# A DLRM top tower on one core: the gram of each 256 rows in eight batches instead of four

**Profile.** How to read it: one execution, slowest core, us unless ns; L and a number is a source line. 1 busy time by engine, 2 the same in 40 slices (tenths; PEclk the granted TensorE clock), 3 DMA queues, 4 the chain that set the end, 5 groups by cost and what they waited for, 6 DMA issues and landing times.

```text
span 409.9 us, 13077 instructions
## 1 busy us (share of the span) xinstructions
PE 381.4 (93%) x5388; PEld 349.7 (85%) x5388; DVE 287.5 (70%) x1205; ACT 162.5 (40%) x311; POOL 273.2 (67%) x274
## 2 busy tenths in 40 slices
PE   2865987999999999999999999999999999998987
PEld 2865776998999899988999899989999899988865
DVE  2999998997998469953998199847995499303200
ACT  3745653543543244323632254314532353322221
POOL 5888888777777777777777777777777777100200
PEclk9989889999999999999999999999999999999999
DMA  4545614111342333122412241133312211110100
GB/s 92 151 140 159 207 19 122 28 30 36 72 104 55 71 84 80 29 56 55 124 28 42 66 126 28 30 76 76 81 30 57 46 27 30 28 34 4 45 11 1
DMA packets 21402, 26.43 MB, mean 64 GB/s; under 512 B 9825, under 2 KB 14145, under 8 KB 20465
## 3 DMA queue, kind: packets, MB, share of 16 engines
q0 software_dynamic: 8384, 8.60, 13.2%
q1 hardware_dynamic: 12816, 16.93, 12.3%
q10 hardware_dynamic: 144, 0.07, 0.1%
HBM read 21.30 MB, written 0.07 MB: 52 GB/s over the span
## 4 chain that ended last, share of the span: by engine, by line
PE 80%; POOL 12%; issue 3%; SPq 2%; DMA 1%; ACT 1%; DVE 1%; POOLq 0%; DVEq 0%
PE turn_ps L383 42%; PE mlp_ps L412 12%; POOL rows L316 10%; PE gram_ps L400 8%; PE mlp_ps L422 6%; PE mlp_ps L354 5%; PE mlp_ps L357 3%; POOL split_sb L303 2%; PE mlp_ps L429 2%; SPq L213 1%; PE gram_ps L436 1%; SPq L279 0%; DMA index<-ids 0%; DMA pairs<-dense 0%; DMA pairs<-folded 0%
## 5 line engine op out<-in xcount | busy, mean ns | idle before, releaser
L316 POOL DMA_INDIRECT rows<-tbl,index x256 | 259.9, 1015 | 79.0 <-issue 68.9
L628 DVE TENSOR_SCALAR onehot<-place,codes_sb 125x256 bf16<-125x256 f16 x1136 | 245.1, 307 | 8.2 <-PE turn_ps L383 4.3
L383 PE MATMUL turn_ps<-split_sb,onehot 125*128 125x192 bf16 x2272 | 209.9, 249 | 13.0 <-POOL split_sb L303 12.1
L383 PEld LDWEIGHTS turn_ps<-split_sb,onehot 125*128 125x128 bf16 x2272 | 190.2, 99 | 19.1 <-POOL split_sb L303 13.7
L519 ACT CAST parts<-turn_ps 128x384 bf16<-128x384 f32 x128 | 61.4, 479 | 123.5 <-PE turn_ps L383 122.7
L606 DVE COPY y_room<-mlp_ps 1x256 f32<-1x256 f32 x8 | 5.0, 628 | 78.7 <-PE mlp_ps L429 78.7
L412 PE MATMUL mlp_ps<-pairs,w_sb 128*128 128x256 f32 x256 | 56.9, 380 | 1.0 <-DMA pairs<-dense 1.0
L412 PEld LDWEIGHTS mlp_ps<-pairs,w_sb 128*128 128x128 f32 x256 | 48.0, 190 | 7.8 <-DMA pairs<-dense 1.5
L496 ACT COPY emb_t<-mlp_ps 128x512 f32<-128x512 f32 x58 | 34.0, 586 | 14.1 <-PE mlp_ps L354 11.0
L400 PE MATMUL gram_ps<-emb_t 64*64 64x64 f32 x2048 | 37.4, 221 | 1.7 <-issue 1.0
L400 PEld LDWEIGHTS gram_ps<-emb_t 64*64 64x64 f32 x2048 | 33.2, 134 | 6.6 <-issue 6.6
(11 more groups left out here) (39 smaller groups left out, 129.1 us busy)
## 6 DMA issues: line engine op xcount, KB each, us to landing
place<-ids_scratch SPq DMA_DIRECT2D x6, 1000.0 KB
rows<-tbl,index POOLq DMA_INDIRECT x256, 2.8
pairs<-folded SPq DMA_DIRECT2D x122, 32.0 KB
emb_t<-tbl SPq DMA_DIRECT2D x8, 250.0 KB
folded<-tbl SPq DMA_DIRECT2D x5, 312.5 KB
w_sb<-w SPq DMA_DIRECT2D x1, 1024.0 KB
y_room<-tbl SPq DMA_DIRECT2D x2, 312.5 KB
w_sb<-w SPq DMA_DIRECT2D x1, 512.0 KB
```

The costliest lines, as they stand in the source:

```text
L316: nc.gpsimd.indirect_dma_start(rows[:, s % 2, slot - UNITS, t, :], None, tables[f][:, :], bass.IndirectOffsetOnAxis(index[:, s, t, f:f + 1 ...
L383: last = nc.tensor.matmul(turn_ps[:, n % 2].rearrange("p k b -> p (k b)")[:, t * PARTS * DIM:(t + 1) * PARTS * DIM], onehot[:, n % RING, c ...
L628: last = nc.vector.tensor_scalar(onehot[:, n % RING, c, :], place[:, parity, u, :], codes_sb[:, CODE_AT[SPAN[u]] + c:CODE_AT[SPAN[u]] + c ...
```

**Timings so far.**

- time, median of 3: 410.57 us (410.45 to 411.05)
- the profiled execution: its time, its span: 411.67 us, 409.9 us
- TensorE matmul busy: 381.4 us, 93% of the span
- VectorE busy: 287.5 us, 70%
- GpSimd busy: 273.2 us, 67%
- ScalarE busy: 162.5 us, 40%
- chain of work that ended last: TensorE 80%, GpSimd 12%
- gram matmuls (L400): 37.4 us in 2048 instructions
- gram copy (L512): 18.8 us, 32 of 586 ns
- gram fold (L613): 23.0 us, 32 of 720 ns

**Computes.**

```python
e = jnp.stack([tbl_0[ids[:, 0]], ..., tbl_31[ids[:, 31]]], axis=1)   # 2048 x 32 x 64
gram = jnp.einsum('bnd,bmd->bnm', e, e)                              # 2048 x 32 x 32
rows, cols = jnp.triu_indices(32, k=1)
z = gram[:, rows, cols]                                              # 496 pairs a sample
h = jnp.concatenate([z, dense_ctx], axis=1)                          # 2048 x 512
h = jnp.maximum(h @ W_top1 + b_top1, 0.0)                            # 512 x 512
h = jnp.maximum(h @ W_top2 + b_top2, 0.0)                            # 512 x 256
y = h @ W_top3                                                       # 256 x 1
```

**Change tried.** A batch now holds 8 groups of four samples per tile pair (`BATCH_Q`) instead of 16, so a step has eight batches and each of the eight slots has one. The PSUM tile keeps its size (`BANK_Q`): a batch uses the first half of its bank. The cost that the pacing of the gathers gives a batch is halved with it. Every loop over batches (`GRAM_IN_SLOT`, the waits on `gram_ready`, `first_copied`, `second_copied`) follows from `GRAM_BATCHES`, now 8.

```diff
-BATCH_Q = 16
+BATCH_Q, BANK_Q = 8, 16
 GRAM_BATCHES = QUADS // BATCH_Q
 GRAM_IN_SLOT = range(GRAM_BATCHES)
...
-CHUNK_COST, TURN_COST, GRAM_COST, LAYER_COST, LAST_COST = 16, 60, 130, 350, 90
+CHUNK_COST, TURN_COST, GRAM_COST, LAYER_COST, LAST_COST = 16, 60, 65, 350, 90
...
-        gram_ps = ps("gram_ps", [P, 2, TILES, BATCH_Q // TILES, 2, SIDE * HALF], fp32)
+        gram_ps = ps("gram_ps", [P, 2, TILES, BANK_Q // TILES, 2, SIDE * HALF], fp32)
...
                 nc.scalar.copy(
                     folded[:, parity, :, :, BATCH_Q * k:BATCH_Q * (k + 1)].rearrange("p i j (q t) -> p (i j) q t", t=TILES),
-                    gram_ps[:, k % 2, :, :, 0, :].rearrange("p t q ij -> p ij q t")).then_inc(first_copied, 1)
+                    gram_ps[:, k % 2, :, 0:BATCH_Q // TILES, 0, :].rearrange("p t q ij -> p ij q t")).then_inc(first_copied, 1)
...
-                    gram_ps[:, k % 2, :, :, 1, :].rearrange("p t q ij -> p ij q t")).then_inc(second_copied, 1)
+                    gram_ps[:, k % 2, :, 0:BATCH_Q // TILES, 1, :].rearrange("p t q ij -> p ij q t")).then_inc(second_copied, 1)
```

**After the run.** Slower: a run takes 3.0% more time than it did.

| | before | changed |
|---|---|---|
| median | 412.3 us | 425.0 us |
| lowest to highest | 410.45 to 413.62 (10 runs) | 420.2 to 426.07 (10 runs) |
| the profiled execution: its time, its span | 411.67, 409.9 us | 426.09, 423.9 us |
| mean granted clock of it | 0.986 | 0.979 |

The ratio is 1.0303, 95% interval 1.0268 to 1.0338: the change makes the kernel 3.0% slower, 12.5 us of 412.3 (the medians alone differ by 12.7). One of the ten runs took 420.2 us at a mean granted clock of 0.996; no trace shows which slow stretch it was spared.

What follows compares the result with a forecast made beforehand. The prediction took TensorE to bound the kernel from step 0 on. It summed 410.6 + 7.5 (more gram batches) + 0.7 (late folding at the end) = 418.8 us, range 413.5 to 422.

Steps and rivals of the forecast that it cites:

- its starting point, 410.6 us: Whole kernel before the change: the time of 410.6 us to which the forecast added its terms.
- TensorE bounds the middle, and cheaper folds on VectorE bring nothing there: Middle steps: TensorE never waits for an engine, so cheaper, earlier folds on VectorE gain nothing; only additions to TensorE's stream count.
- 28 more stays in the gram at 0.27 us, 7.5 us in all: Steps 0 to 6: four more batches each, 28 in all, at 0.27 us fixed price, add 7.5 us.
- Late folding costs nothing in the middle: Middle steps: folds end with the step, at no cost, as layer 1 reads pairs and dense over 25 us later.
- Late folding costs 0.7 us at the end: Last step: dense lands 1.6 us late for layer 1; a 0.99 us later wait absorbs part, leaving 0.7 us.
- Eight gated batches in the last step cancel against smaller copies to within 0.5 us: Last step: back-to-back batches wait for folds; two more semaphore rounds and smaller copies cancel to within 0.5 us.
- The other side, 409.6 us with gaps hidden next to the long layer matmuls: Whole kernel: gaps add nothing, half-long last copy and fold bring pairs 0.65 us forward, 409.6 us; chance of faster 0.05.

**Why the prediction was right in its direction and too small.**

**The main cause.** The kernel is 12.5 us slower for two reasons, which add up to 12.1 us in the two profiles. In steps 0 to 6 TensorE goes into the gram and back eight times instead of four, at 0.25 us each: 7.1 us. At the end, the folds of the last but one step finish half a step later, so the first layer 1 behind the last step finds no input and then runs at a lower clock: 5.04 us. The forecast of 418.8 us is 6.2 us under the measured 425.0. Of these, 1.7 are its starting point, 410.6 us, where the kernel before measured 412.3 in the ten runs beside the changed one; most of the rest is the end, forecast at 0.7 us.

**TensorE bounds the middle, and cheaper folds on VectorE bring nothing there: right.** With eight half batches, but two in each of the first four slots, a middle step took 44.26 us, as before.

**28 more stays in the gram at 0.27 us, 7.5 us in all: right in mechanism and size, the size partly by luck.** They measured 7.1 us, 0.25 each. The step went from 44.26 to 45.26 us. The price belongs to the separate stay, not to the batch: two half batches in a row cost TensorE what one whole batch does (1.21 us for 64 instructions). Nor does it belong to the place among the layers: four whole batches in slots 1, 3, 5 and 7 kept the step at 44.14 us. The prediction read 0.35 us from the rows of a whole batch and took less on the guess that some gaps would be shared. No gap is shared: the weight loads sit idle 0.16 us ahead of each batch between lookups, 0.33 behind layers 1 and 2 and 0.44 behind layer 3. It was the reading that was too high: a half batch takes 0.78 us between lookups and a whole one 1.30, so 64 loads take 1.04 us of the stream, not 0.95, and 0.26 are left as the fixed part. The two errors cancelled. What a stay changes is the shape: the gram uses the array as 64x64 tiles, all its neighbours use 125 or 128 rows. In the trace after, the change from bf16 lookups to float32 layer 1, both on the wide array, shows no gap of the weight loads (222.67 + 1.60 = 224.27, and the next starts at 224.26); a gap stands ahead of the gram, and one of 0.16 us ahead of layer 3, whose tile is 128x1:

```profile
222.67 1.60 PEld L383 LDWEIGHTS turn_ps<-split_sb,onehot 125*128 125x128 bf16 x20
...
224.26 3.32 PEld L412 LDWEIGHTS mlp_ps<-pairs,w_sb 128*128 128x128 f32 x16
...
238.84 0.52 PEld L429 LDWEIGHTS mlp_ps<-h,w_sb 128*1 128x1 f32 x4 [0.16 <-issue]
```

The Trainium skill, page "TensorEngine Tiling (Array Packing)", section "Key Properties", says that a change of tiling mode drains TensorE; the 0.16 to 0.44 us ahead of each stay agree with that.

**Late folding costs nothing in the middle: right.** Only one wait of layer 1 for dense inputs stands in the whole profile after, the one at the end.

**Late folding costs 0.7 us at the end: the step that failed.** It cost some 4.5 us: the end was 5.04 us longer in the changed kernel, and only 0.5 us longer when the last but one step alone was folded early. The prediction had the dense inputs land 16.4 us after the start of the last step, 1.6 us late, and let the second layer 1 make up 0.99. Measured, the first layer 1 started 19.18 us after that point instead of 14.73, which is 4.45 us late (2.72 of it waiting; the gram of the last step fills the rest, at no cost of its own, as the inputs were not there before); it ran 1.7 us longer; the second one's wait gave back 1.1. Together that is the 5.04 us. Two terms were mis-sized or left out:

- The time on the queue was taken from one step of the kernel before: 10.08 us to issue 16 transfers, then 1.3 us until they had landed, 11.4 in all. In the changed kernel the same 16 took 10.89 us to issue (one issue alone 1.41 us, the others 0.6), and 3.1 us passed before the dense transfers began, 14.0 in all. That is 2.6 of the missing 2.8 us. The one step was also a short sample: over steps 0 to 6 these transfers took 11.3 to 12.4 us in the kernel before and 12.0 to 14.0 us in the changed one, so a longer one was to be allowed for. The chain of waits after shows the 1.41 us issue and the long landing; its columns are start, length and what the end hung on:

```profile
379.21 1.41 SPq L213
...
387.63 3.70 DMA pairs<-folded
391.34 0.71 SPq L279
...
393.50 1.85 DMA pairs<-dense
...
395.39 8.86 PE mlp_ps L412 x32
```

- A wait was priced at its own length. After 2.7 us without work TensorE's granted clock was 0.65 and 0.63 in the next two windows, and layer 1 took 8.86 us instead of 7.17. With that wait filled by idle transposes the clock stayed at 1.00, layer 1 took 7.17 us and the kernel 421.7. The Trainium skill, page "TensorE: Matmul & The Clock Gate", section "What's actually happening", puts it that the idle array falls back to half the clock and activity releases it; the runs here agree, with 0.50 as the lowest value, behind a wait of 4.98 us.

That late folding makes this loss was shown from both sides. Whole batches in slots 1, 3, 5 and 7, with no more stays than before, made the kernel 5.3 us slower, with a 4.98 us wait. The changed kernel with only the last but one step folded early lost 7.9 us to the kernel before instead of 12.5, and its end was 0.5 us longer than before instead of 5.04.

**Eight gated batches in the last step cancel against smaller copies to within 0.5 us: wrong for the step, nearly right for the end.** With the folds early, from the first of its gram to layer 1 the last step was 1.2 us longer than before (6.90 us against 5.68); a shorter wait ahead of the last layer 1 gave 0.5 of it back, and the whole end was 0.5 to 0.7 us longer. In the changed kernel itself this is hidden, since the dense inputs come later still.

**The other side, 409.6 us with gaps hidden next to the long layer matmuls: wrong.** The idle time of the weight loads ahead of a stay is 0.33 us next to the layer matmuls, not less than the 0.16 next to lookups, and the step grew by its full 1.0 us. It is not dearer there either: four whole batches in slots 1, 3, 5 and 7 made the step 0.1 us shorter.

**Left open.** Why the transfers of that stretch take longer was not settled. In the changed kernel and in the one with late whole batches two and three packets of the DMA queue that the page lists as "instruction" fall in the same stretch, where before there was none; but one packet fell there in each of the two kernels with early folds, which issued in 10.26 and 10.84 us. No run takes these packets away. That the drain of the array is the mechanism of the 0.25 us is also not shown by a run of its own, only that the stay is the unit that costs. And each wait behind which the clock fell at the end stood right behind the thin gram of the last step (4.8 us busy of 7.5); whether a wait as long behind dense work does the same was not tried.

**What to carry to other kernels.**

Where TensorE is the bound, count how often its stream goes to work of another shape and back, not how many batches there are: here a further stay in a 64x64 shape costs 0.25 us, while a further batch next to its like costs nothing where no fold is waited for. A queue's time read from one step is one sample; read it over all steps before it decides a wait. Spreading work evenly over slots also moves its consumers' data to the end of the step; check the last steps by themselves, where the distance to the consumer is shortest. A wait of a few us on TensorE is to be priced with the slower clock behind it, here 2.7 us of wait and 1.7 us more (behind thin work, the only case measured).

**What the runs showed of the hardware that was not expected.**

The same 32 matmul instructions of layer 1 took 7.17 us behind busy time, 8.86 us behind a wait of 2.7 us and 9.70 us behind one of 4.98 us. The thin gram work of the last step (4.8 us busy of 7.5) did not make the clock fall by itself: in the kernels with early folds it was as thin, and layer 1 took 7.17 us right behind it.

The same 16 transfers of 32 KB, issued by the same queue, took between 11.4 us (before) and 14.0 us (changed) from the first issue to the first dense transfer, with no gathers moving at that time. From step to step of one kernel, gathers or not, the spread is of the same kind: 11.3 to 12.4 us before, 12.0 to 14.5 us with whole batches in slots 1, 3, 5 and 7.
